# One graph layer: the table's edges summed in groups of 4 tiles, four PSUM banks for them, three for the head's, each add two steps late

## The diff under test

The sums over the table's tiles go by units of 4 tiles instead of groups of 8. The windows (nodes that one sum spans) go from 64 to 152 down to 36 to 82, and with them the width of the one-hot matrices and of TensorE's products on them. The space for the one-hots then holds 20 of them instead of 15, and 36 tiles of gathered rows instead of 26. Units take turns in four PSUM banks (two before), the head's tiles in three (two before), two and one of these taken from `zps`. VectorE adds a unit, or a head tile, two steps after its last one-hot, where it was one. There are 263 adds of units instead of 132. SyncE still fetches 20 tiles, nearly all at the places they had among the 1051 (the last three at 935 or 943, 983 and 1039); ScalarE still fetches 9, the first six of them 16 to 24 tiles later. The minima and spans of the units' nodes are worked out by halves of a group (not shown).

```diff
 NZS = 4
-NY = 26
-NOH = 15
+NY = 36
+NOH = 20
+UT = 4
+NAP = 4
+LAG = 2
 LNT = 14
...
 NABS = 8
-NHOH = 4
+NHOH = 5
+NHP = 3
 REL_STEP = 1
...
 WIN_BLOCK = 12
-WINS = (64, 72, 80, 88, 96, 108, 116, 124, 134, 142, 152)
+WINS = (36, 40, 46, 50, 54, 60, 64, 68, 72, 76, 82)
 WIN = max(WINS)
...
-    units = [(g, range(GT)) for g in range(NGZ - 1)] + [(NGZ - 1, range(NZT - (NGZ - 1) * GT))]
-    seq = [(HEAD + g * GT + i, u, k, len(tiles)) for u, (g, tiles) in enumerate(units) for k, i in enumerate(tiles)]
...
+    NU = GT // UT
+    units = [range(u * UT, min((u + 1) * UT, NZT)) for u in range(math.ceil(NZT / UT))]
+    seq = [(HEAD + t, u, k, len(tiles)) for u, tiles in enumerate(units) for k, t in enumerate(tiles)]
     assert len(seq) == NZT
...
         if rows <= ACT_BATCH * NHB:
-            act_tile_at.append(rows * (NZT * 0.82) / (ACT_BATCH * NHB) + 40)
+            act_tile_at.append(rows * (NZT * 0.82) / (ACT_BATCH * NHB) + 60)
         else:
-            act_tile_at.append(NZT * 0.82 + (rows - ACT_BATCH * NHB) * 0.36 + 40)
+            act_tile_at.append(NZT * 0.82 + (rows - ACT_BATCH * NHB) * 0.36 + 45)
     owner, queue_at, nsp, nact = {}, 0, 0, 0
-    for u, (_, tiles) in enumerate(units):
+    for u, tiles in enumerate(units):
         queue_at += len(tiles)
-        if u >= len(units) - 2:
+        if u >= len(units) - NU or u % NU < NU - 1:
             continue
...
     def window(u):
-        return WINS[u // WIN_BLOCK]
+        return WINS[u // (WIN_BLOCK * NU)]
...
     epi_width = [min(BANK, NT * P // 2 - n * BANK) for n in range(NEPI)]
-    done_unit = DONE_GROUP - HG - 1
+    done_unit = (DONE_GROUP - HG) * NU - 1
     epi_after = [unit_end[done_unit] + (n + 1) * DONE_STEP for n in range(EPI_EARLY)]
...
-            u = seq[t][1]
-            ch, g = divmod(u, GA)
+            ch, g = divmod(seq[t][1] // NU, GA)
             if r % REGS == 0:
...
             e.dma_start(to[r:r + 1, :], table[bass.ds(at_row, 1), :]).then_inc(landed, 16)
...
+        def head_psum(t):
+            return (mps[:, 0, :], mps[:, 1, :], zps[:, 0, :])[t % NHP]
...
+        def unit_psum(u):
+            return (aps[:, 0, :], aps[:, 1, :], zps[:, 1, :], zps[:, 2, :])[u % NAP]
...
+        def halves_psum(n):
+            return (zps[:, 0, :], zps[:, NZB - 1, :], mps[:, 0, :], mps[:, 1, :])[n % NZB]
...
                 e.wait_ge(s_e1, n + 1)
-                e.activation(acc[:, n * EPI:n * EPI + w], zps[:, n % NZB, 0:w], ACT.Relu, bias=cols[:, 0:1]).then_inc(s_eh, 1)
+                e.activation(acc[:, n * EPI:n * EPI + w], halves_psum(n)[:, 0:w], ACT.Relu, bias=cols[:, 0:1]).then_inc(s_eh, 1)
...
-                added = [0]
+                bases = [e.alloc_register(f"base{k}") for k in range(GT)]
+                added, heads = [0], []
...
                     added[0] += 1
-                    base = e.value_load(base_i[0:1, u:u + 1], min_val=0, max_val=N - 1)
+                    if u % GT == 0:
+                        e.load(bases, base_i[0:1, u:u + GT])
+                    base = e.snap(bases[u % GT], min_val=0, max_val=N - 1)
                     e.wait_ge(s_agg, unit_end[u] + 1)
...
                     win = acc[:, bass.ds(base, window(u))]
-                    e.tensor_tensor(win, win, aps[:, u % 2, 0:window(u)], ALU.add).then_inc(s_acc, 1)
+                    e.tensor_tensor(win, win, unit_psum(u)[:, 0:window(u)], ALU.add).then_inc(s_acc, 1)
...
                     win = sacc[:, bass.ds(off, w)]
-                    e.tensor_tensor(win, win, mps[:, t % 2, 0:w], ALU.add).then_inc(s_hadd, 1)
+                    e.tensor_tensor(win, win, head_psum(t)[:, 0:w], ALU.add).then_inc(s_hadd, 1)
...
                                         ALU.is_equal, ALU.mult).then_inc(s_oh, 1)
-                        if k == size - 1 and u >= 1:
-                            add_up(u - 1)
+                        if k == size - 1 and u >= LAG:
+                            add_up(u - LAG)
                         if t - NOH - 1 in epi_after:
...
                                         ALU.is_equal).then_inc(s_hoh, 1)
-                        if t not in chunk_from:
-                            add_head(t - 1)
-                        if t + 1 in HEAD_ENDS:
-                            add_head(t)
+                        heads.append(t)
+                        while len(heads) > (0 if t + 1 in HEAD_ENDS else LAG):
+                            add_head(heads.pop(0))
                     elif kind == "flush":
...
                         e.wait_ge(s_hout, t + 1)
-                add_up(len(units) - 1)
+                for u in range(len(units) - LAG, len(units)):
+                    add_up(u)
                 e.wait_ge(s_acc, len(units) + NCLEAR)
...
                     e.wait_ge(s_ez, emptied[s_ez])
+                    e.wait_ge(s_me, len(METAS))
                 if n >= NZB:
...
                 for h in range(2):
-                    last = e.matmul(zps[h * F:(h + 1) * F, n % NZB, 0:w], lhsT=stack2[:, :], rhs=both[:, :, h, :],
+                    last = e.matmul(halves_psum(n)[h * F:(h + 1) * F, 0:w], lhsT=stack2[:, :], rhs=both[:, :, h, :],
                                     start=True, stop=True)
...
                 by_relation = sacc.rearrange("p (n r) -> p r n", r=HALF)
+                e.wait_ge(s_ez, emptied[s_ez])
                 for kind, t, *r in sums:
...
                         _, u, k, size = seq[t]
-                        if k == 0 and u >= 2:
-                            e.wait_ge(s_acc, u - 1 + NCLEAR)
+                        if k == 0 and u >= NAP:
+                            e.wait_ge(s_acc, u - NAP + 1 + NCLEAR)
                         if t in pool_nth:
...
                         h, w = (k % 2) * F, window(u)
-                        e.matmul(aps[h:h + F, u % 2, 0:w], lhsT=rows, rhs=oh[:, t % NOH, 0:w],
+                        e.matmul(unit_psum(u)[h:h + F, 0:w], lhsT=rows, rhs=oh[:, t % NOH, 0:w],
                                  start=(k < 2), stop=(k >= size - 2)).then_inc(s_agg, 1)
...
                         e.wait_ge(s_hoh, t + 1)
-                        if t >= 2:
-                            e.wait_ge(s_hadd, t - 1)
-                        e.matmul(mps[:, t % 2, 0:w], lhsT=ab[:, t % NABS, :, :].rearrange("p a f -> p (a f)"),
+                        if t >= NHP:
+                            e.wait_ge(s_hadd, t - NHP + 1)
+                        e.matmul(head_psum(t)[:, 0:w], lhsT=ab[:, t % NABS, :, :].rearrange("p a f -> p (a f)"),
                                  rhs=hoh[:, t % NHOH, 0:w], start=True, stop=True).then_inc(s_hagg, 1)
...
                         if r[0] == 0:
```

More of the change, by code:

```diff
@@ L225, in rgcn_kernel @@
         chunk_f = sb("chunk_f", [1, NHK])
-        over = sb("over", [1, 2 * NHK + len(WINS)])
+        over = sb("over", [1, 2 * NHK + NU * len(WINS)])
         hm = sb("hm", [P, 2, 3, HB])
@@ L239, in rgcn_kernel @@
         cols = sb("cols", [P, 4])
-        gstat = sb("gstat", [P, 2, 3])
-        base_i = sb("base_i", [1, NGZ], I32)
+        gstat = sb("gstat", [P, 2, 3, NU])
+        base_i = sb("base_i", [1, NGZ * NU], I32)
         flag_f = sb("flag_f", [1, 2])
@@ L785, in stats_of_groups @@
             def stats_of_groups():
-                e.tensor_copy(base_i[:, :], mps[0:1, 0, 0:NGZ])
-                e.tensor_reduce(flag_f[:, 0:1], mps[0:1, 0, DONE_GROUP - HG:NGZ], AX, ALU.min)
-                for k, w in enumerate(WINS):
[L789 to L795, removed]
+                spans = over[:, 2 * NHK:].rearrange("p (h k) -> p h k", h=NU)
+                e.tensor_copy(base_i[:, :].rearrange("p (g h) -> p h g", h=NU),
+                              mps[0:1, 0, 0:NU * NGZ].rearrange("p (h g) -> p h g", h=NU))
+                e.tensor_reduce(spans, mps[0:1, 1, 0:NU * NGZ].rearrange("p (h k g) -> p h k g", h=NU, g=WIN_BLOCK),
+                                AX, ALU.max).then_inc(s_me, 1)
+                e.wait_ge(s_me, len(METAS))
+                e.tensor_reduce(flag_f[:, 0:1], base_i[:, done_unit + 1:NGZ * NU], AX, ALU.min)
+                for k, w in enumerate(WINS):
+                    last = e.tensor_scalar(spans[:, :, k:k + 1], spans[:, :, k:k + 1], float(w - 1), None, ALU.subtract)
                 link(last)
@@ L822, in rows_of_table, with parts @@
             def rows_of_table(ch, g):
+                def parts(a):
+                    return a[0:g, ch, :].rearrange("p (h n) -> p h n", h=NU)
+                low, high, span = (gstat[0:g, ch, k, :] for k in range(3))
                 e.wait_ge(s_zin, 16 * 19)
-                e.tensor_reduce(gstat[0:g, ch, 0:1], dst_i[0:g, ch, :], AX, ALU.min)
+                e.tensor_reduce(low, parts(dst_i), AX, ALU.min)
                 e.scalar_tensor_tensor(out=last_rows[0:g, ch, :], in0=src_i[0:g, ch, GE - P:GE], scalar=float(R),
                                        in1=ety_i[0:g, ch, GE - P:GE], op0=ALU.mult, op1=ALU.add)
-                link(e.tensor_reduce(gstat[0:g, ch, 1:2], dst_i[0:g, ch, :], AX, ALU.max))
```

(10 more changed lines are left out.)

## The program it belongs to

```python
# N = 12500 nodes, F = 64 features, E = 200000 edges sorted by dst, R = 64 relations
h = maximum(layernorm(x), 0)                          # (N, F)
W = einsum('rb,bio->rio', comp, basis)                # (R, F, F)
msg = h[src] * edge_weight1
s = segment_sum(msg, etype * N + dst, R * N).reshape(R, N, F)
g = relu(einsum('rni,rio->no', s, W) + bias)
y = g + relu(h @ res_w.T + res_b)
out = x + (y - mean(y)) * rsqrt(var(y) + 1e-5) * gamma + beta   # mean, var over the nodes
```

## The kernel as it stood

| | |
|---|---|
| median of 3 runs | 3021.35 us (3006.48 to 3025.79) |
| the profiled execution | 3000.81 us, its span 2999.0 us |
| granted TensorE clock over the span | 0.674 |
| busy: PE, DVE, ACT, POOL | 57%, 32%, 32%, 49% |
| first DMA of a table row by SyncE and last one | 948.8 and 2962.4 us |

### One profiled run, no edit

One profiled execution on the slowest core, in us unless ns is written; L12 is line 12 of the kernel. 1 busy time (PEld: TensorE's weight loads), 2 busy tenths in 40 slices (PEclk: granted clock), 3 DMA queues, 4 the chain that ended last, 5 costly groups with the idle time before them and its releaser, 6 DMA issues.

```text
span 2999.0 us, 36000 instructions
## 1 busy us (share of the span) xinstructions
PE 1723.1 (57%) x6549; PEld 855.5 (29%) x6549; DVE 950.5 (32%) x3078; ACT 963.3 (32%) x2171; POOL 1476.4 (49%) x1548
## 2 busy tenths in 40 slices
PE   2477787677776453655466556757675655531112
PEld 1233233222323332333233233333232322221011
DVE  3521000110001453544335443543444525222112
ACT  1365566555558232322223222221213212000001
POOL 6455555455553653544465345545464544543440
PEclk9988889788888555555575556556576767765556
DMA  6277678677777111111111111111111111100114
GB/s 122 85 310 279 262 292 325 254 276 287 295 284 262 36 33 24 35 28 31 25 30 34 26 26 29 29 30 25 26 33 24 33 21 26 21 16 13 18 19 86
DMA packets 134341, 308.03 MB, mean 103 GB/s; under 512 B 63721, under 2 KB 66829, under 8 KB 108796
## 3 DMA queue, kind: packets, MB, share of 16 engines
q1 hardware_dynamic: 72260, 236.64, 20.7%
q0 software_dynamic: 49088, 50.36, 9.1%
q10 hardware_dynamic: 12768, 18.71, 2.3%
HBM read 79.75 MB, written 225.83 MB: 102 GB/s over the span
## 4 chain that ended last, share of the span: by engine, by line
SPq 41%; issue 31%; PE 20%; another core or an unknown queue 3%; DVE 2%; ACT 2%; DMA 1%; ACTq 0%; DVEq 0%
SPq L368 28%; PE zps L1083 18%; SPq L367 8%; SPq L366 4%; ACT zst L537 1%; DMA wp<-z_table 1%; PE zps L1039 1%; PE aps L1194 0%; DVE shared L751 0%; SPq L393 0%; DVE shared L761 0%; ACT res L566 0%; ACTq L533 0%; DVE zst L1033 0%
## 5 line engine op out<-in xcount | busy, mean ns | idle before, releaser
L514 POOL DMA_INDIRECT shared<-z_table,idx_all x1022 | 980.6, 959 | 1036.0 <-PE aps L1194 645.0
L1083 PE MATMUL zps<-wp,res 128*128 128x512 bf16 x2352 | 609.1, 416 | 176.2 <-issue 89.6
L487 POOL DMA_INDIRECT acc<-in_x,idx_all x512 | 493.7, 964 | 404.9 <-DMA head_rows<-acc 251.6
L1194 PE MATMUL aps<-shared 128*64 128x64 f32 (+10 forms) x2044 | 440.5, 366 | 372.8 <-DVE shared L955 210.9
L537 ACT ACTIVATE zst<-zps 128x512 f32<-128x512 f32 (+1 forms) x784 | 450.5, 600 | 305.9 <-PE zps L1083 200.1
L1207 PE MATMUL mps<-res 128*128 128x160 f32 (+4 forms) x1024 | 499.1, 594 | 11.9 <-issue 8.2
L1194 PEld LDWEIGHTS aps<-shared 128*64 128x64 f32 x2044 | 261.4, 192 | 689.2 <-issue 664.0
L947 DVE TENSOR_TENSOR zst<-zst,mps 128x160 f32 (+4 forms) x512 | 188.4, 368 | 641.8 <-PE mps L1207 473.7
L659 ACT ACTIVATE res<-res,hw 128x64 f32<-128x64 f32 x512 | 175.7, 343 | 671.2 <-issue 246.9
L1083 PEld LDWEIGHTS zps<-wp,res 128*128 128x128 bf16 x2352 | 230.8, 104 | 546.0 <-issue 202.3
L1194 PE MATMUL aps<-shared,wp 128*64 128x152 f32 (+10 forms) x58 | 17.3, 396 | 580.4 <-DMA wp<-z_table 578.0
(11 more groups left out here) (143 smaller groups left out, 721.3 us busy)
## 6 DMA issues: line engine op xcount, KB each, us to landing
z_table<-zst SPq DMA_DIRECT2D x194, 1024.0 KB
wp<-z_table SPq DMA_DIRECT2D x2560, 0.2 KB
wp<-z_table ACTq DMA_DIRECT2D x1152, 0.2 KB
head_rows<-acc SPq DMA_DIRECT2D x64, 256.0 KB
shared<-z_table,idx_all POOLq DMA_INDIRECT x1022
res<-head_rows ACTq DMA_DIRECT2D x62, 256.0 KB
acc<-in_x,idx_all POOLq DMA_INDIRECT x512
out_x<-zst SPq DMA_DIRECT2D x12, 256.0 KB
```

The costliest lines, as they stand in the source:

```text
L487: e.indirect_dma_start(out=ring[:, b % NRING, i, :], out_offset=None, in_=x, in_offset=bass.IndirectOffsetOnAxis(ap=idx_all[:, t:t + 1], a ...
L514: e.indirect_dma_start(out=ys[:, q % NY, :], out_offset=None, in_=table[:, :], in_offset=bass.IndirectOffsetOnAxis(ap=idx_all[:, col:col + ...
L1083: last = e.matmul(to, lhsT=stationary(px, pw), rhs=moving(px, pw), start=(a == 0), stop=(a == 2))
L1194: e.matmul(aps[h:h + F, u % 2, 0:w], lhsT=rows, rhs=oh[:, t % NOH, 0:w], start=(k < 2), stop=(k >= size - 2)).then_inc(s_agg, 1)
```

## Forecast, written ahead of the run

The prediction took SyncE's row-by-row fetches (2013.5 us) to bound the table stage, with other stages untouched; its terms summed to 0 to -2 us. It forecast 3017 us, 2992 to 3036 us in 8 cases of 10.

## On the chip

Run time went up by 431.9%.

| | before | after |
|---|---|---|
| median (10 runs each) | 3008.92 us (3002.11 to 3026.5) | 16025.93 us (16017.92 to 16040.99) |
| ratio, 95% interval | | 5.3188 (5.3078 to 5.3298) |
| the profiled execution's span | 2999.0 us | 16018.6 us |
| granted TensorE clock over the span | 0.674 | 0.523 |
| instructions | 36000 | 72913 |

A forecast was written before the change was run, and what follows sets the result against it.

The forecast's parts named there:

- the table stage would run as before: Table stage: SyncE keeps its 20 tiles, 128 rows a tile and last place, tile 1039 of 1051, so 2013.5 us stay.
- the windows only as less work: Table stage, other engines: narrower one-hots and products and less TensorE waiting for VectorE's adds, against 131 more VectorE adds.
- the worst case some 3075 us: Table stage: if half of SyncE's 20 tiles went from 100.7 to 106 us, the time would be near 3075 us.
- SyncE's stream bounds the table stage: Table stage: SyncE's 2560 row DMAs take 2013.5 us, hardly waiting (29.0 us); TensorE idles 578.0 us for these rows.
- this stream keeps its 2013.5 us: SyncE's row fetches in the table stage: 0.787 us a row, 100.7 us a tile, 2013.5 us in all, unchanged.
- what the change does lies beside it: Table stage: other engines' shortened work lies beside SyncE's stream; time freed in TensorE becomes longer waiting for row-by-row tiles.
- denser gathers slow SyncE's issues: Table stage, strongest way to a slowdown: ScalarE's row fetches or denser gathers slow SyncE; over 1% slower, chance 0.06.
- The gain behind the last row: Products behind the last landed row: perhaps 1 us off 2.99 us for 21 records, plus a small VectorE add or two.

## Afterwards

### Why the prediction was wrong

**That the table stage would run as before.** The prediction kept SyncE's 20 tiles, its 128 rows a tile and so its 2013.5 us of row fetches, and took for granted that the kernel still takes the program that has them. The kernel has two programs for its second stage, a fast one (the fast path) and a general one for data that the windows don't fit, and chooses by a flag that it works out at run time. After the change it takes the general one, and SyncE fetches not one row. This is the main cause, and it is shown: the first half of the last group spans 88 nodes, because its 704 unused places are filled with the last 704 edges, and the new window of 82 allows 81. One such span sets the flag to 0, and all 1563 tiles go through the general program's loop (gather a tile's rows, sum them, add them to DRAM), one after another at 9.25 us, 14450 us from the first gather to the last, with 507 us ahead of them, in which the edges are loaded once more. With those places filled from nearer edges and all else as changed, the kernel took 3142.44 us and not 16026; with the last window 90 nodes wide it took 3143.21 us; and the kernel before, with nothing changed but its last window one node too small, took 15880.51 us. The diff showed the windows nearly halved, and the kernel's source has a run-time test that compares with them; the prediction spoke of the windows only as less work, and named as the worst case some 3075 us. The trace of the kernel before shows that a flag is worked out and that each engine loads it, but the branch that wasn't taken leaves no row, and no row says how near the test is to failing. The source and the inputs do.

**That SyncE's stream bounds the table stage.** It does, on the fast path. In the changed kernel with the last group filled from nearer edges (below: with the nearer fill) TensorE's last wait, 46.88 us, ends with SyncE's last row at 3122.39 us, 36 us before the end of the span, as it did before (2963.65 of 2999.0 us). One reading behind this step was loose: the 578.0 us that TensorE waited in the kernel before were put down to SyncE's rows alone, and 52 us of them, in 2 of the 22 waits, were for ScalarE's.

**That this stream keeps its 2013.5 us, as its count of rows and the places of the last tiles are kept, and that what the change does lies beside it.** This failed on the fast path too, by a smaller amount. Two traces of the kernel before have 2013.5 and 2013.6 us; the changed kernel with the nearer fill has 2140.4 us, and took 1.0254 (1.0171 to 1.0336) of the time before on the same chip. That chip is a slower one (3051.89 us before the change, and 3016.51 us on another), so up to some 35 us of the 127 may be its own; on the chip of the 2013.6 us, two variants of the changed kernel have 2098.9 and 2123.1 us. The prediction took 0.787 us a row as a fixed price, with SyncE waiting for no one. It is a mean over very different paces: about 0.52 us a row while GpSimd waits, and 1.05 us while it gathers without a pause, in the kernel before; the second is 1.20 to 1.24 us in the changed one. That the price depends on what GpSimd does is read from the traces; no run took the gathers away. The prediction did name the direction (denser gathers slow SyncE's issues) and put it down as the unlikely side, with a chance of 0.06 for over 1%.

**The gain behind the last row, about 1 us.** The 21 short products there took 2.00 us from the first to the end of the last (3122.65 to 3124.65 us, in the changed kernel with the nearer fill) where they took 2.99 us, so this was right, and it is nothing beside the rest.

What stays open is which part of the change raises the price of a row without a pause in GpSimd's gathers. With 26 buffers of gathered rows and not 36 the ratio was 1.0299 (1.023 to 1.0368), with ScalarE's row-by-row tiles at their old offsets 1.0314 (1.0257 to 1.0371), both with the nearer fill; neither takes it away, though each may hold a small part: SyncE's first 128 rows took 147 us with 26 buffers, 158 to 167 us with 36, and 141 us before the change. The units of 4 tiles, the four banks, the one-hot buffers and the later adds are left, and weren't tried apart.

### What to carry to other kernels

A kernel with a fallback has its speed guarded by a test on the data. Whoever changes a size that this test compares with has to work the test out on the inputs first, the padding of the last block included: it is data to the test, though it adds nothing to the result. When a time goes up severalfold, read the names and counts of part 5 before any duration; instructions that were never there mean another program, not a slower one. And a stream that "waits for nothing" can still be slowed by a neighbour: compare its pace in stretches where the neighbour is idle and where it is not before taking its mean as a price.

### What the runs showed of the hardware

In these traces SyncE's instruction stream is slow while GpSimd gathers. The chain of waits in the changed kernel with the last group filled from nearer edges, where SyncE is the chain, first with GpSimd gathering without a pause, then with GpSimd waiting (start us, us, what; 372 is the line with the register operation, 373 the one with the DMA):

```profile
2808.12 0.70 SPq L373
...
2809.55 0.73 SPq L372
...
2810.30 0.71 SPq L373
```

```profile
1862.05 0.23 SPq L373
1862.28 0.05 issue
1862.33 0.04 SPq L372
...
1862.41 0.03 SPq L373
1862.44 0.03 issue
1862.47 0.23 SPq L373
```

A row is three short instructions (a register operation of 44 ns, a move of 29 ns, the DMA of 225 ns, by their medians). Beside the gathers steps of 0.70 us stand at all three kinds, the register operation too, which moves no row. Over this trace, 20 to 25% of SyncE's instructions of each of these kinds took over 600 ns within 1.3 us of the start of a gather, and 1 of 3196 with the last gather over 5 us past; ScalarE's stream, which also issues row fetches, has 9 to 10% such ones for the same kinds, and VectorE's register operations and moves have none. What holds the sequencer in these 0.70 us the trace doesn't show.

When GpSimd waits, the other engines mostly stand still as well, so one of them could be what slows SyncE. The same trace speaks against it. Within 1.3 us of a gather's start, and with TensorE, VectorE and ScalarE all idle, 103 of SyncE's 328 instructions took over 600 ns; with the last gather over 5 us past and one of those three at work, it was 1 of 141.

The Trainium skill, page "DMA: Bandwidth & Descriptors", section "Issuing engines are not separate DMA queues", says that DMAs from the scalar, sync and gpsimd engines run on the same 16 DMA engines and interleave, and that issuing from several saves only the sequencer's time. On which of the 16 engines the two kinds meet, no run here shows. In this case the sequencer's time was itself not independent of the other issuer: it was 0.46 us a row in a stretch of 24 us in which GpSimd waited, and 2.2 us in one in which it gathered without a pause, with the DMA engines busy 1% and 13%.
